# First gates in one stretch, the mixer's maximum spread later on TensorE, tanh and copies ahead of the mixer's high parts on ScalarE

### What is the reference?

```python
xn = layernorm(x)
a, b = tanh(xn @ Wa.T + ba), tanh(xn @ Wb.T + bb)      # S = 64 gates each
h_t = a_t * h_(t-1) + b_t                              # scan over the tokens
x = x + xn + h @ Wout.T + bout
q, k = ctx @ Wq.T + bq, ctx @ Wk.T + bk
x = x + layernorm(x) @ softmax(q @ k.T).T              # over the 1024 features
x = x + layernorm(x) @ sum_r(factors[r]) / sqrt(8) + bias
```

### Which lines change?

Three lists of calls are put into another order; no function changes. On TensorE the last three quarters of the first gates follow each other, and `spread_largest(0)` comes after `turn_xn1(6)` where it had come before `turn_xn1(5)`. On ScalarE `tanh(0)` and the copies of the four turned tiles of the core's own tokens come ahead of `high_mixer()`. On VectorE `scan(0)` comes after one staged addition instead of two and `low_mixer()`, and `low_mixer()` after four staged additions and `energy_max(2)`.

```diff
@@ -499,8 +499,8 @@
 
             project(0), project(1), normalise_x(0), normalise_x(1), keep_xn1(0), normalise_x(2), project(2)
             normalise_x(3), project(3), keep_xn1(1), keep_xn1(2), keep_xn1(3), normalise_x(4), normalise_x(5)
-            normalise_x(6), exponentials(0), exponentials(1), divide(0), normalise_x(7), divide(1), high_mixer()
-            tanh(0), keep_xn1(4), keep_xn1(5), keep_xn1(6), keep_xn1(7), residual(0), high_probs(0), exponentials(2)
+            normalise_x(6), exponentials(0), exponentials(1), divide(0), normalise_x(7), divide(1), tanh(0)
+            keep_xn1(4), keep_xn1(5), keep_xn1(6), keep_xn1(7), high_mixer(), residual(0), high_probs(0), exponentials(2)
             residual(1), divide(2), residual(2), residual(3), high_probs(1), exponentials(3), high_probs(2), divide(3)
             tanh(1), factors_max(0, 0), high_probs(3), high_states(), exponentials(4), exponentials(5), divide(4)
             square(0), square(1), normalise_x1(0), high_probs(4), divide(5), high_xn2(0), normalise_x1(1)
@@ -681,9 +681,9 @@
 
             xn1_statistics(0), xn1_statistics(1), xn1_statistics(2), xn1_statistics(3), xn1_statistics(4)
             xn1_statistics(5), xn1_statistics(6), xn1_statistics(7), energy_max(0), energy_max(1), mixer_max()
-            inverse(0), largest_spread(0), inverse(1), scale(0), add_staged(2), low_mixer(), scan(0), add_staged(1)
-            energy_max(2), add_staged(1), low_probs(0), inverse(2), add_staged(1), energy_max(3), add_staged(1)
-            low_probs(1), inverse(3), add_staged(1), low_probs(2), scan(1), energy_max(4), low_probs(3), low_states()
+            inverse(0), largest_spread(0), inverse(1), scale(0), add_staged(1), scan(0), add_staged(1)
+            energy_max(2), add_staged(2), low_mixer(), low_probs(0), inverse(2), add_staged(1), energy_max(3)
+            add_staged(1), low_probs(1), inverse(3), add_staged(1), low_probs(2), scan(1), energy_max(4), low_probs(3), low_states()
             energy_max(5), inverse(4), add_staged(1), first_result(0), first_result(1), first_result(2)
             first_result(3), add_staged(1), inverse(5), energy_max(6), energy_max(7), low_probs(4), low_xn2(0)
             add_staged(1), inverse(6), add_staged(1), inverse(7), add_staged(1), low_probs(5), add_staged(1)
@@ -833,8 +833,8 @@
             pe.wait_ge(ident_ready, 1)
             projections(0, 0), projections(0, 1), projections(0, 2), projections(0, 3), projections(1, 0)
             projections(1, 1), projections(1, 2), turn_xn1(0), projections(1, 3), turn_xn1(1), turn_xn1(2)
-            turn_xn1(3), energies(0), energies(1), gates(0, 0, 0), turn_xn1(4), gates(0, 1, 1), spread_largest(0)
-            turn_xn1(5), gates(0, 2, 2), turn_xn1(6), gates(0, 3, 3), turn_xn1(7), energies(2), turn_probs(0)
+            turn_xn1(3), energies(0), energies(1), gates(0, 0, 0), turn_xn1(4), gates(0, 1, 3), turn_xn1(5)
+            turn_xn1(6), spread_largest(0), turn_xn1(7), energies(2), turn_probs(0)
             turn_probs(1), gates(1, 0, 1), energies(3), gates(1, 2, 2), turn_probs(2), gates(1, 3, 3), energies(4)
             turn_probs(3), energies(5), energies(6), mixer(0), mixer(1), mixer(2), mixer(3), turn_probs(4)
             energies(7), turn_xn2(0), turn_probs(5), attend(0, 0, 0, 0), turn_xn2(1), attend(0, 0, 1, 2)
```

### What did one profiled run look like?

The page is one execution under the profiler, slowest core; times in us unless marked ns, Lnnn a source line. Parts: engine busy times, 40 slices in busy tenths (PEclk is TensorE's granted clock), DMA queues, the critical chain, the costliest instruction groups (busy, mean ns, idle before and its releaser), DMA issues.

```text
span 186.1 us, 2670 instructions; the slowest of 8 cores (182.5 to 186.1 us)
## 1 busy us (share of the span) xinstructions
PE 169.2 (91%) x722; PEld 88.2 (47%) x722; DVE 132.6 (71%) x193; ACT 101.9 (55%) x122; POOL 42.6 (23%) x77
## 2 busy tenths in 40 slices
PE   6799699749699999939999999999999999999992
PEld 6244374344364553415755545445445454444452
DVE  1003829876785979998984798689999999958332
ACT  0005697698699987689887224957153652024000
POOL 1000424530111111461262027121251340000000
PEclk9998889966999888985899999999998889999999
DMA  4999999999999999999999999999999945110023
GB/s 98 247 260 334 290 326 367 323 315 269 316 273 300 287 303 289 291 267 291 261 306 306 286 331 294 331 240 335 216 343 300 246 132 113 56 60 0 0 113 115
DMA packets 14398, 45.72 MB, mean 246 GB/s; under 512 B 1728, under 2 KB 2496, under 8 KB 14384
## 3 DMA queue, kind: packets, MB, share of 16 engines
q1 hardware_dynamic: 11792, 36.12, 58.3%
q0 software_dynamic: 2592, 9.44, 26.2%
HBM read 43.45 MB, written 2.10 MB: 245 GB/s over the span
## 4 chain that ended last, share of the span: by engine, by line
PE 46%; DMA 28%; DVE 8%; issue 6%; SPq 6%; POOL 2%; ACT 2%; DVEq 0%; POOLq 0%; ACTq 0%
PE ps L721 40%; DMA f_sum<-f_in 20%; DMA rows<-x_in 8%; PE ps L715 6%; DVE f_sum L607 3%; DVE stats L525 3%; SPq L248 2%; SPq L252 1%; SPq L247 1%; DVE pt_lo L551 1%; POOL rstd L312 1%; ACT woutT L485 1%; POOL shift L320 1%; ACT turned_a L467 1%; ACT pt_hi L423 1%
## 5 line engine op out<-in xcount | busy, mean ns | idle before, releaser
L721 PE MATMUL ps<-pt_hi,turned_b 128*128 128x512 f16 x128 | 41.8, 390 | 0.1
L607 DVE TENSOR_TENSOR f_sum<-f_sum,stage 128x1024 f32<-128x1024 f32 x21 | 25.6, 1220 | 0.9 <-issue 0.3
L721 PE MATMUL ps<-pt_lo,turned_b 128*128 128x512 f16 x64 | 25.0, 390 | 0.0
L721 PE MATMUL ps<-f_first,turned_a 128*128 128x512 f16 x96 | 23.5, 401 | 0.0
L334 POOL DMA_DIRECT2D f_sum<-f_in x14 | 12.5, 911 | 40.2 <-DMA f_sum<-f_in 38.6
L721 PE MATMUL ps<-f_sum,turned_a 128*128 128x512 f16 (+1 forms) x108 | 21.1, 355 | 0.0
L721 PEld LDWEIGHTS ps<-pt_hi,turned_b 128*128 128x128 f16 x128 | 12.8, 100 | 15.3 <-issue 2.6
L312 POOL TENSOR_TENSOR rstd<-spread,minus_half 128x1 f32<-128x1 f32 x16 | 11.8, 738 | 27.4 <-DVE spread L532 26.2
L715 PE MATMUL ps<-ident,front 128*128 128x128 f32 x96 | 14.1, 299 | 3.7 <-ACT front L363 3.5
L773 PE MATMUL ps<-turned_a,wabT 128*128 128x512 f32 x32 | 17.4, 677 | 0.0
L731 PE MATMUL ps<-turned_b,wqkT 128*128 128x512 f32 x32 | 15.9, 648 | 1.3 <-DMA turned_b<-ctx_in 1.3
(11 more groups left out here) (88 smaller groups left out, 250.4 us busy)
## 6 DMA issues: line engine op xcount, KB each, us to landing
stage<-f_in SPq DMA_DIRECT2D x21, 512.0 KB, 13.5
f_sum<-f_in POOLq DMA_DIRECT2D x14, 512.0 KB, 9.3
f_sum<-f_in SPq DMA_DIRECT2D x8, 512.0 KB, 17.5
front<-f_in SPq DMA_DIRECT2D x8, 512.0 KB, 14.6
turned_b<-ctx_in SPq DMA_DIRECT2D x8, 256.0 KB, 6.3
front<-x_in SPq DMA_DIRECT2D x4, 512.0 KB, 10.5
rows<-x_in SPq DMA_DIRECT2D x4, 512.0 KB, 16.1
probs<-f_in SPq DMA_DIRECT2D x4, 512.0 KB, 15.0
```

Of the source, the lines that this page charges most:

```text
L607: V.tensor_tensor(f_piece(h, a), f_piece(h, a), staged(n), ALU.add)\
L721: done = mm(ps, stationary(a), moving(b), start=first and n == 0, stop=last and n == 2)
```

### How fast was the old version?

| | us |
|---|---|
| median of 3 runs | 188.08 (187.99 to 203.08) |
| profiled execution, its own time | 187.57 |
| its span, slowest core / fastest core | 186.1 / 182.5 |
| PE busy | 169.2 (91%) |
| VectorE busy | 132.6 (71%) |
| ScalarE busy | 101.9 (55%) |
| GpSimd busy | 42.6 (23%) |
| DMA, mean rate over the span | 246 GB/s |

### What did the forecast say?

TensorE was taken as the bound from 84 us, its start set by GpSimd's chain of accumulating DMAs; -2.4 us up to the mixer and +2.4 of new wait gave 0, so 187.8 us, range 185.6 to 189.4.

### What happened to the run time?

The kernel now needs 8.6% more time.

The kernel after took 203.04 us (median of 6 runs, 202.59 to 203.76), against 188.04 us of the kernel before (median of 6 runs, 187.27 to 203.08, two of them above 202). The ratio is 1.086, with a 95% interval of 1.076 to 1.096. In some executions of either kernel one or more pairs of neighbouring cores (0 and 1, 2 and 3, 4 and 5, 6 and 7) run with a granted TensorE clock of 0.81 from some moment to nearly the end, and the time is that of the slowest core.

What follows compares the result with a forecast made beforehand.

Steps and rivals of the forecast that it cites:

- the time follows the moment at which the second normalised x is turned: From 84 us TensorE is busy 68.72 of 69.00 us, so that turn, at 81.66 us, sets the end.
- The lead of 2.4 us up to the mixer: Between 36 and 51 us ScalarE loses its 2.38 us wait before the tanh, so the mixer comes about 2.4 us sooner.
- The end of the idle stretch before 84 us: GpSimd's DMA chain fixes it; an earlier mixer waits, TensorE's idle 3.1 us (79 to 84 us) growing to 5 or 6.
- The way to the other side, crowded accumulating DMAs: After 50 us earlier staged loads slow four 9.30 us DMA links by a tenth each: 191.8 us; slower by over 2%: 0.05.

Runs made afterwards that it cites:

- the third measurement of the kernel after: The kernel after, unchanged, measured once more on another chip beside the kernel before: 203.19 us in 7 executions, against 201.71 us of before.

### Why was the prediction wrong?

**The main cause.** The 15 us are TensorE's clock and not the order of the work as such. In each of the 19 executions of the kernel after whose cores were recorded, at least one of the four pairs of neighbouring cores had a mean granted clock of 0.81 to 0.86. Where such a core was profiled, it stood at 0.81 from its fall to the end, but for short stretches at 1.2 GHz (0.81 lies between the two levels of 1.2 and 2.4 GHz, nearer the upper). The median span of its cores that kept their clock was 185.6 us, against 184.7 of before: 0.9 us. That of the cores of fallen pairs was 200.8 us. From 84 us on TensorE is the bound (on such a core busy 68.86 of the 69.00 us from 84 to 153), so every matmul counts: the float16 products take a median of 437 ns on a core at 0.81 and 379 on one with its clock, and the time reported is that of the slowest core, for which one pair of four is enough.

**Whether the change lowered the clock: shown in part only.** The 15 us did not come back when the two kernels were measured side by side on two chips. The kernel after took 202.55 us against 202.85 of before on the one, and 203.19 against 201.71 on the other, for there before itself had a pair at 0.81 in 10 of 11 and 11 of 17 executions. In the first measurement, too, two of the six runs of before were above 202 us. Of the pairs, 8 of 16 of the kernel after were at 0.81 on the one chip against 18 of 44 of before, and on the other 18 of 28 against 13 of 68. So the chip counts for much, and the change at most for a part.

That part can be read from the moment at which the clock falls. A fall at 33 or 34 us, seen in kernels with either order, comes ahead of the first instruction that the change moves. In the profile of the kernel after two other pairs fell at 59 to 61 us, some 4 to 5 us after TensorE had restarted behind a new wait of 2.2 to 3.2 us before the fourth energies (`energies(3)`). By the mean clock, 19 of the 76 pairs of the kernel after fell that late and stayed down, and none of the 232 of before; none of the 68 in two variants of after from which the wait was taken, by putting the second gates ahead of the fourth energies or the first turned probabilities ahead of the mixer's parts; and 3 of 72 in the kernel before with such a wait added. So the wait seems to be needed but not enough: with TensorE's old order back, or only its rest at 36 us, and the wait left in, none of 40 fell late, though on the chip that is least prone to a fall and on which the kernel after was not measured. Two things keep this from being shown. The division by mean clock, at 0.846, rests on nine profiled pairs (counted from 0.85 on, the late falls are 8 of 76 in after, none of 232 in before and 1 of 72 in before with the wait). And a fall at this time needs no new wait: in the first profile of the kernel before all eight cores went to 0.81 at 57 to 59 us, and came back at 69 to 74. Why a fall stays, why gates at one go and a wait together should do it, and why a chip differs from another stays open.

**The step that failed: "the time follows the moment at which the second normalised x is turned".** It holds for a core that keeps its clock: over the cores that kept it in three profiled executions of after, and the eight of one of before, that moment was 81.1 us in the median of either, and the span 184.4 and 184.6 us. But the step took for granted that the granted clock after 84 us would be that of the profile of before, and cores at 0.81 needed 200.8 us. The times of before had a warning in them, one run of 203.08 us beside two of 188, which the range of 185.6 to 189.4 us left no room for.

**The lead of 2.4 us up to the mixer: wrong too, though the lead ahead of it came.** The prediction had TensorE up to 5.2 us ahead when it turns tile 7, and ScalarE, and with it the mixer, 2.4 us. On the same cores the tanh began at 41.9 us in the median, against 46.9 before, and tile 7 was turned at 43.4 against 48.4: 5.0 us sooner, close to what was foreseen for TensorE. ScalarE's high part of the first turned probabilities came 1.5 us sooner, not 2.4, for before it had stood 1.5 us ahead of the tanh on the median core and not the 2.38 of the one core that was read. But the prediction followed TensorE and ScalarE only, and not VectorE's list. There the change puts one more staged addition and the mixer's low parts, which now come late, ahead of the low part of the same probabilities. This came only 0.5 us sooner, and the fourth energies, which did not wait before, wait 2.6 to 4.4 us for the bank that it frees (on core 2 3.31 us, ended by VectorE's write at L551). The mixer began at 69.2 us against 69.6, a lead of 0.4. The profile that was read misled here as well: its core 2 had a granted clock of 0.81 from 59 to 73 us, so its mixer, at 72.27 us, looked later than the order of the work makes it.

**The end of the idle stretch before 84 us: held.** By the prediction a chain of accumulating DMAs on GpSimd ends it, whatever the mixer does. GpSimd's second mean stood behind the issue of an accumulating DMA in either kernel (by the kernel's text; the row of the issue in the kernel after names VectorE), and came on core 2 at 77.46 us after and 77.16 before; the turn of the second normalised x, at 81.16 and 80.86. With most of the lead gone there was little to absorb, so that a lead would have been absorbed remains an argument. One sign speaks for it: in one execution of before the mixer of core 2 began 1.3 us ahead of that of core 3 (68.10 and 69.37), and both turned the second normalised x at the same time (80.86 and 80.84).

**The way to the other side, crowded accumulating DMAs: did not happen.** Staged loads that start sooner were to make these DMAs slower by a tenth. Their median from issue to landing is 9.3 us on the pages of before and after alike.

### What carries over to other kernels?

A wait that is filled on one engine has to be followed through the lists of all the engines that share its banks: here 5.0 us won up to 43 us were down to 0.4 at the mixer, since VectorE had three operations more ahead of the one that frees a bank. When the time is that of the slowest of eight cores, look at the granted clock of every core before explaining a difference in microseconds, and count executions and pairs rather than comparing two medians: here a median lay near 188 or near 203 us by which kind of execution was the more frequent. And measure on more than one chip: the same kernel before had 7 of 120 pairs at 0.81 on one and 18 of 44 on another.

### What did the runs show of the hardware?

The granted clock falls by pairs of neighbouring cores: in no recorded execution had one core of a pair a mean clock under 0.9 and the other not, and pairs of the same die differ (in the profile of the kernel after, cores 0 and 1 at 0.84 and 0.83, 2 and 3 above 0.95). The Trainium skill, "TensorE: Matmul & The Clock Gate", section "Seeing it yourself", tells of a peak-current limiter that takes a whole die to 13/16 of the clock and holds it there while the load lasts. The ratio, 0.81, agrees with these traces. That it takes the whole die does not, and the measurement decides. The holding agrees with core 6 of after, which stayed at 0.81 from 62 us until its last matmul, but for some 82 to 89 us at 1.2 GHz, behind a wait. It does not agree with the first profile of the kernel before, where core 2 fell at 58 us and came back at 73 with TensorE busy:

```profile
58.00:66.00 8.00, 8.00 (x23) 3.88 (x22) 5.83 (x7) 7.76 (x10) 1.11 (x2) 0.82 1.03 298
66.00:72.00 6.00, 6.00 (x19) 3.06 (x18) 4.87 (x5) 4.92 (x8) 1.72 (x2) 0.81 1.06 312
72.00:79.00 7.00, 6.67 (x28) 2.93 (x27) 7.00 (x12) 4.58 (x7) 2.24 (x6) 0.96 1.05 279
```

What TensorE did before a fall at 33 us: on core 0 in the third measurement of the kernel after it was busy for all of the 3 us before, and the mean clock went from 1.00 to 0.85 in the next row, where the first gates follow on the energies:

```profile
30.00:33.00 3.00, 3.00 (x9) 1.32 (x8) 2.69 (x7) 2.81 (x3) 2.03 (x6) 1.00 1.04 324
33.00:36.00 3.00, 3.00 (x14) 1.81 (x13) 2.32 (x7) 2.37 (x2) 1.23 (x4) 0.85 0.96 302
```

Core 4 of the same execution was just as busy in both stretches (3.00 of 3.00) and kept 1.00, so a busy TensorE by itself does not foretell which pair falls.
